# Second half's tokens kept as bf16 rows and transposed by DMA on the way back, and weight pieces rounded by ScalarE in two passes

## What was changed

The normalised tokens of half 1 are already made once as f32 rows (token on partition) by `normalise_fp32`, for their peaks. The change keeps these: GpSimd issues one DMA for each 128 tokens that casts them to bf16 rows in DRAM, and SyncE reads them back with four DMA transposes, of 512 tokens by 1024 channels each, into the regions of `R[2]` in which the blocks lay before. The first (`xn_load(3)`) is issued early in K of half 0, the others where `xn_load` stood. `xt_load`, `xn_store`, `centre_tile`, `normalise_tile` and the two rows that they needed are gone. The first pieces of the FFN weight and the first K results now wait for the row stores, since they share memory. `SUM_AT` is moved by 4 groups at its start, with a closer step. In `quant_pass` two passes (add a large constant, then the sign of what is left after subtracting it) stand in place of four.

```diff
-SUM_AT = [first(0, SK) + 8 + 4 * p for p in range(NKEYS)]
+SUM_AT = [first(0, SK) + 12 + (7 * p) // 2 for p in range(NKEYS)]
-PASS_AT = {QUANT_AT[k] + i: (k, i) for k in range(NDVE, 32) for i in range(4)}
-QUANTISED = {QUANT_AT[k] + (0 if k < NDVE else 3): k for k in range(32)}
+PASS_AT = {QUANT_AT[k] + i: (k, i) for k in range(NDVE, 32) for i in range(2)}
+QUANTISED = {QUANT_AT[k] + (0 if k < NDVE else 1): k for k in range(32)}
-XN_AT = {first(0, SK) + 5 + 3 * i: i for i in range(16)}
-XN_AT.update({first(0, SV) + 2 + 3 * i: 16 + i for i in range(16)})
+TURN_AT = first(0, SK) + 2
+KEEP_AT = {n + 2: a for n, a in MOM_AT.items()}
-    xn1_d = nc.dram_tensor("xn1", [3, 128, 4096], TOKENS, kind="Internal").ap()
+    xn1_d = nc.dram_tensor("xn1", [HALF, D], TOKENS, kind="Internal").ap()
...
# SyncE
         def xn_load(k):
-            for key in d_xs[0:4] if k == 0 else d_xs[4:6]:
-                e.wait_ge(key, 32 if k == 0 else 64 * k)
-            e.wait_ge(p_mm, at(0, 2 * NQ - 1, (1, 6, 7)[k]) + 1)
-            e.dma_start(out=R16[2][:, k * 4096:(k + 1) * 4096], in_=xn1_d[k]
-                        ).then_inc(d_xl[k], 16)
+            t, half = ((0, 1), (1, 0), (1, 1), (0, 0))[k]
+            for key in d_xs[4 * t:4 * t + 4]:
+                e.wait_ge(key, 16)
+            if k < 3:
+                e.wait_ge(p_mm, at(0, 2 * NQ - 1, (1, 6, 7)[k]) + 1)
+            e.dma_start(out=R16[2][:, k * 4096:(k + 1) * 4096].rearrange(
+                "p (c n) -> p c n", n=512),
+                in_=xn1_d[t * 512:(t + 1) * 512, half * 1024:(half + 1) * 1024],
+                transpose=True).then_inc(d_xl[k], 16)
         def piece_load(p):
             if p < 3:
                 e.wait_ge(v_pk[1], 8)
+                for key in d_xs[5:8]:
+                    e.wait_ge(key, 16)
             if n == 28:
                 store_cols(0)
-                e.wait_ge(d_cols[0], 64)
-                load_row(BA, NEGMEAN, 1, d_BA)
-                load_row(BB, RSTD, 1, d_BB)
             if n == 30:
                 e.wait_ge(v_pk[1], 8)
-                for i in range(8):
-                    xt_load(i)
                 store_cols(1)
                 for p in range(3):
                     piece_load(p)
-            if n in XN_AT and XN_AT[n] < 8:
-                xt_load(XN_AT[n] + 8)
-            if n in XN_AT and 15 <= XN_AT[n] < 29:
-                ...
-            if n in XN_AT and XN_AT[n] >= 8:
-                xn_store(XN_AT[n])
+            if n == TURN_AT:
+                xn_load(3)
...
# TensorE, first Q group of half 1
-                        e.wait_ge(v_xn, 8)
+                        e.wait_ge(d_xl[3], 16)
...
# VectorE: normalise_tile(i) and its 32 calls are gone
# VectorE and ScalarE, first K results of half 0
+                if r == 0 and h == 0:
+                    for key in d_xs:
+                        e.wait_ge(key, 16)
...
# ScalarE, quant_pass
             e.wait_ge(a_wq, done)
-            if i == 1:
-                e.activation(buf, buf, AF.Relu, bias=consts[:, 1:2], scale=-1.0
-                             ).then_inc(a_wq, 1)
-            elif i == 2:
-                e.activation(buf, buf, AF.Relu, bias=consts[:, 2:3], scale=-1.0
-                             ).then_inc(a_wq, 1)
-            else:
-                if b >= 1:
-                    e.wait_ge(d_q[j], 16 * b * (2 if j < 2 else 1))
-                e.activation(quad[j], buf, AF.Identity, bias=consts[:, 3:4]).then_inc(a_wq, 1)
+            if b >= 1:
+                e.wait_ge(d_q[j], 16 * b * (2 if j < 2 else 1))
+            e.activation(quad[j], buf, AF.Sign, bias=consts[:, 1:2]).then_inc(a_wq, 1)
...
# GpSimd
-        def centre_tile(i):
-            ...
+        def keep_rows(a):
+            e.wait_ge(a_xf[1], a - 7)
+            e.dma_start(out=xn1_d[(a - 8) * 128:(a - 7) * 128, :], in_=xsub(a)
+                        ).then_inc(d_xs[a - 8], 16)
         for n, (h, stg_, ob, t) in enumerate(GROUPS):
-            if n in XN_AT:
-                centre_tile(XN_AT[n])
+            if n in KEEP_AT:
+                keep_rows(KEEP_AT[n])
```

More of the change, by code:

```diff
@@ L300, in build_nc @@
     rows_d = nc.dram_tensor("rows", [4 * T], F32, kind="Internal").ap()
-    NEGMEAN, RSTD, QFACTOR, YSCALE = range(4)
+    NEGMEAN, _, QFACTOR, YSCALE = range(4)
     st = ExitStack()
@@ L337, in build_nc @@
     wsc = sb("wsc", [128, 4], F32)
-    consts = sb("consts", [128, 4], F32)
+    consts = sb("consts", [128, 2], F32)
     nmax = sb("nmax", [128, 4, 4], F32)
@@ L360, in build_nc @@
     KVx = KVf.rearrange("p (b k c) -> p b k c", k=2, c=256)
[L361 to L365, removed]
     wf_keys = [KVx[:, 20 + 4 * i:24 + 4 * i, 1, :] for i in range(3)]
@@ L398, in build_nc @@
     d_mask = sem("d_mask")
-    d_xs = [sem(f"d_xs{i}") for i in range(6)]
+    d_xs = [sem(f"d_xs{i}") for i in range(8)]
     a_wq = sem("a_wq")
-    d_xl = [sem(f"d_xl{i}") for i in range(3)]
+    d_xl = [sem(f"d_xl{i}") for i in range(4)]
     d_as = [sem(f"d_as{i}") for i in range(3)]
@@ L422, in build_nc @@
     d_S = sem("d_S")
-    d_xt = [sem(f"d_xt{i}") for i in range(11)]
     d_wf = [sem(f"d_wf{i}") for i in range(9)]
@@ L434, in build_nc @@
     v_xt = sem("v_xt")
-    v_xn = sem("v_xn")
     v_wa = sem("v_wa")
@@ L468, in build_nc @@
     g_norm = sem("g_norm")
-    g_xn = sem("g_xn")
     g_d = sem("g_d")
@@ L507, in wf_in @@
         return d_wf[5 + p % 2], 16 * ((32 - NEARLY) // 4 + (p - 32) // 2 + 1)
[L509 to L518, removed]
     def piece_src(p):
@@ L593, in quantised @@
     def quantised(k):
-        return (v_wq, 2 * k + 2) if k < NDVE else (a_wq, 4 * (k - NDVE) + 4)
+        return (v_wq, 2 * k + 2) if k < NDVE else (a_wq, 2 * (k - NDVE) + 2)
     def kv_out(h, r, i, t):
@@ L649, in load_row @@
                         ).then_inc(key, 16)
[L651 to L668, removed]
-        def xn_load(k):
-            for key in d_xs[0:4] if k == 0 else d_xs[4:6]:
-                e.wait_ge(key, 32 if k == 0 else 64 * k)
-            e.wait_ge(p_mm, at(0, 2 * NQ - 1, (1, 6, 7)[k]) + 1)
-            e.dma_start(out=R16[2][:, k * 4096:(k + 1) * 4096], in_=xn1_d[k]
-                        ).then_inc(d_xl[k], 16)
+        def xn_load(k):
+            t, half = ((0, 1), (1, 0), (1, 1), (0, 0))[k]
[7 more added lines that the diff above has]
+                transpose=True).then_inc(d_xl[k], 16)
         def mixed_store(k):
@@ L703, in piece_load @@
                 e.wait_ge(a_wa, NEARLY)
-            elif p == NEARLY + 1:
-                e.wait_ge(v_xn, 32)
             elif p in (NEARLY + 2, NEARLY + 3):
@@ L806, in sync_prog @@
                     piece_load(p)
-            if n in XN_AT and XN_AT[n] < 8:
-                xt_load(XN_AT[n] + 8)
-            if n in XN_AT and 15 <= XN_AT[n] < 29:
-                i = XN_AT[n]
-                for k in (16, 17, 18) if i == 15 else (i + 3,):
-                    xt_load(k)
-            if n in XN_AT and XN_AT[n] >= 8:
-                xn_store(XN_AT[n])
+            if n == TURN_AT:
+                xn_load(3)
             if n == at(0, 2 * NQ - 1, 1):
@@ L849, in sync_prog @@
             if n == at(1, 2 * NQ - 1, 5):
+                e.wait_ge(d_cols[0], 64)
                 e.wait_ge(d_cols[1], 64)
@@ L1120, in tensor_prog @@
         e.wait_ge(d_identh, 16)
-        e.wait_ge(g_init, 6)
+        e.wait_ge(g_init, 4)
         e.wait_ge(d_mask, 16)
@@ L1209, in factor_columns @@
             e.transpose(colsT[:, 32:64], cols[:, 32:64]).then_inc(v_ct, 1)
[L1211 to L1221, removed]
         def all_sums():
@@ L1286, in quad_out @@
             if r == NQ and h == 0 and m in (6, 7):
-                e.wait_ge(v_xn, 16)
                 e.wait_ge(a_wa, NKEYS)
-                for key in d_xs[0:4]:
-                    e.wait_ge(key, 32)
             if m == 5:
@@ L1327, in quant_weight @@
                 e.wait_ge(d_q[j], 16 * b * (2 if j < 2 else 1))
[L1328 to L1332, removed]
             e.tensor_scalar(quad[j], wf_buf(p), wsc[:, 2:3], None,
@@ L1408, in quantise_tile @@
             if s == 0:
-                e.wait_ge(d_BB, 32 + 16 * h)
+                e.wait_ge(d_BB, 16 + 16 * h)
                 e.wait_ge(p_mm, last(1, SV) + 1 if h == 0 else last(0, SO) + 1)
@@ L1549, in vector_prog @@
                 weight_sum(*which)
-            if n in XN_AT:
-                normalise_tile(XN_AT[n])
             if n == WS_AT - 1:
@@ L1646, in quad_out @@
                 e.wait_ge(*((v_pk[1], 8) if h == 0 else (p_av, NBATCH)))
+            if r == 0 and h == 0 and m == 3:
+                for key in d_xs:
+                    e.wait_ge(key, 16)
             if r == NQ and h == 0 and m == 3:
-                e.wait_ge(v_xn, 16)
                 e.wait_ge(a_wa, NKEYS)
-                for key in d_xs[0:4]:
-                    e.wait_ge(key, 32)
             if m == 3:
@@ L1665, in quant_pass @@
             p, j, b = k + 32, J_ORDER[k % 4], k // 4
-            done = 4 * (k - NDVE) + i
```

(5 more changed lines are left out.)

## What the kernel has to compute

```python
x = layernorm-input [2, 8192, 2048]                  # f32
xn = _layernorm(x, axis=-1)
# attention over the 16 heads of ONE token (scores are 16 x 16 per token)
q = apply_rope((xn @ wq.T).reshape(b, s, 16, 128), inv_freq)
k = apply_rope((xn @ wk.T).reshape(b, s, 16, 128), inv_freq)
v = (xn @ wv.T).reshape(b, s, 16, 128)
scores = jnp.einsum('bshd,bstd->bsht', q, k) / jnp.sqrt(128.0)
attn = jnp.einsum('bsht,bstd->bshd', softmax(scores), v).reshape(b, s, 2048) @ wo.T
# FFN with ternary weights and int8 tokens
w_scale = jnp.maximum(jnp.mean(jnp.abs(weight)), 1e-06)
w_quant = jnp.clip(jnp.round(weight / w_scale), -1.0, 1.0)
a_scale = jnp.clip(jnp.max(jnp.abs(xn), axis=-1, keepdims=True), 1e-08, None)
x_quant = jnp.clip(jnp.round(xn * (127.0 / a_scale)), -127.0, 127.0)
ffn = jnp.einsum('bsi,oi->bso', x_quant, w_quant) * (w_scale * (a_scale / 127.0))
out = x + attn + ffn
```

## The kernel as it stood

| what | value |
|---|---|
| measured time, median of 3 runs | 1188.96 us (1183.8 to 1189.11) |
| span of the profiled execution, slowest core | 1180.1 us |
| spans of the 8 cores | 1156.7 to 1180.1 us |
| TensorE busy | 1097.7 us (93%) |
| VectorE busy | 792.0 us (67%) |
| ScalarE busy | 453.5 us (38%) |
| GpSimd busy | 379.4 us (32%) |
| DMA moved, mean rate | 221.65 MB, 188 GB/s |

### Profiler output for the unedited kernel

One profiled execution on the slowest core, in us unless ns is written; L12 is line 12 of the kernel. 1 busy time (PEld: TensorE's weight loads), 2 busy tenths in 40 slices (PEclk: granted clock), 3 DMA queues, 4 the chain that ended last, 5 costly groups with the idle time before them and its releaser, 6 DMA issues.

```text
span 1180.1 us, 20044 instructions; the slowest of 8 cores (1156.7 to 1180.1 us)
## 1 busy us (share of the span) xinstructions
PE 1097.7 (93%) x5580; PEld 520.3 (44%) x5662; DVE 792.0 (67%) x1251; ACT 453.5 (38%) x1016; POOL 379.4 (32%) x426
## 2 busy tenths in 40 slices
PE   4899968998989999799899998999999999999997
PEld 2444433443434555344344444555544444444443
DVE  5568855675664559685555563888888459777944
ACT  5655412322225875437777754555510000000000
POOL 0011122433332333221111112556535454442444
PEclk9999998999999999989999999999999999999999
DMA  9599598999989867669999978864446999744685
GB/s 255 123 216 243 102 183 194 209 173 206 202 184 229 201 144 171 161 146 191 211 232 215 232 164 205 224 129 91 126 152 222 293 220 229 153 107 144 203 270 161
DMA packets 99418, 221.65 MB, mean 188 GB/s; under 512 B 10224, under 2 KB 23536, under 8 KB 96496
## 3 DMA queue, kind: packets, MB, share of 16 engines
q1 hardware_dynamic: 71664, 153.25, 41.9%
q0 software_dynamic: 27648, 67.12, 37.5%
HBM read 249.66 MB, written 37.78 MB: 244 GB/s over the span
## 4 chain that ended last, share of the span: by engine, by line
PE 51%; DMA 20%; DVE 9%; issue 9%; SPq 3%; POOL 3%; ACT 3%; DVEq 1%; POOLq 0%; ACTq 0%
PE mm L951 20%; PE mm L1010 7%; PE sc L1010 6%; PE mm L1060 4%; PE sc L1060 4%; DMA BA<-wf 3%; DMA wfq<-BB 3%; DMA xn<-S 3%; PE tr L1010 3%; PE av L1010 3%; POOL G L1832 2%; DMA KV<-x 2%; PE tr L1060 2%; DMA G<-xr 2%; DMA G<-wf 1%
## 5 line engine op out<-in xcount | busy, mean ns | idle before, releaser
L951 PE MATMUL mm<-R,W 128*128 128x512 bf16 x2021 | 454.1, 382 | 3.6 <-DMA W<-wq 1.3
L951 PEld LDWEIGHTS mm<-R,W 128*128 128x128 f16 x2048 | 198.3, 98 | 232.3 <-issue 9.1
L1705 ACT ACTIVATE G<-sc,nmax 128x128 f16<-128x128 f32 x256 | 90.4, 367 | 108.8 <-DVE nmax L1374 108.8
L1010 PE MATMUL mm<-R,W 128*128 128x512 bf16 x532 | 123.2, 383 | 4.7 <-ACT KV L1653 2.8
L1815 POOL TENSOR_TENSOR G<-G,rsum 128x512 f16<-128x512 f16 x64 | 68.7, 1074 | 155.7 <-DVE rsum L1383 150.0
L1845 POOL TENSOR_TENSOR KV<-KV,G 128x512 f32<-128x512 f32 x51 | 67.1, 1315 | 97.2 <-DVE G L1485 69.8
L1010 PE MATMUL sc<-R,W 128*128 128x512 bf16 x401 | 91.8, 379 | 1.2 <-DVE W L1273 0.4
L1724 ACT ACTIVATE G<-sc 128x512 f32<-128x512 f32 x6 | 3.6, 597 | 214.2 <-PE sc L1060 214.2
L1010 PEld LDWEIGHTS mm<-R,W 128*128 128x128 f16 x544 | 53.2, 98 | 69.1 <-issue 7.5
L1411 DVE TENSOR_TENSOR G<-G,BB 128x512 f32<-128x512 f32 x64 | 60.3, 942 | 33.4 <-POOL G L1832 33.1
L1797 POOL DMA_DIRECT2D W<-wk x52 | 28.0, 539 | 147.1 <-PE av L1010 43.2
(11 more groups left out here) (188 smaller groups left out, 1648.3 us busy)
## 6 DMA issues: line engine op xcount, KB each, us to landing
W<-wfq SPq DMA_DIRECT2D x56, 512.0 KB, 5.2
KV<-xr SPq DMA_DIRECT2D x68, 256.0 KB, 5.4
KV<-x SPq DMA_DIRECT2D x16, 1024.0 KB, 11.7
W<-wq POOLq DMA_DIRECT2D x32, 512.0 KB, 10.3
W<-wo POOLq DMA_DIRECT2D x32, 512.0 KB, 7.7
G<-wf SPq DMA_DIRECT2D x30, 512.0 KB, 8.1
W<-wv POOLq DMA_DIRECT2D x54, 256.0 KB, 8.5
W<-wk POOLq DMA_DIRECT2D x52, 256.0 KB, 8.2
```

The source lines that it names most:

```text
L951: m = e.matmul(mm[mm_bank(n)][:], wt, mov, start=(c == 0), stop=(c == KC - 1))
L1010: last_ = e.matmul(bank, factor(h, r, kind)[:, c * 128:(c + 1) * 128], mov, start=(c == 0 and m in (1, 2, 5)), stop=(c == 7), skip_group_c ...
L1705: m = e.activation(Abuf[b % 3][:, j * 128:(j + 1) * 128], sc[b % 2][:, j * 128:(j + 1) * 128], AF.Exp, bias=nmax[:, n % 4, j:j + 1], accum ...
```

## Forecast, written ahead of the run

TensorE, busy 93% of the span, was taken as the bound. Gains of 14.2 (wait), 3 (clock), 3 (block loads and stores) and 2 us (rounding) made 22, less 3: 1188.96 - 19 = 1170 us, range 1154 to 1187.

## Timing with the edit

Run time went up by 1.8%.

The changed kernel takes 1211.26 us (median of 5 runs, 1196.16 to 1234.06) where the kernel before takes 1183.8 us beside it (1178.75 to 1189.11). The ratio is 1.018 with a 95% interval of 1.0104 to 1.0256: the change makes the kernel slower by 1.8%. The forecast was 1170 us, in 1154 to 1187.

What follows compares the result with a forecast made beforehand.

Steps and rivals of the forecast that it cites:

- these reads back to cost what they cost before: Transposes reading half 1's tokens back: the forecast sum gave them no term; only its slower case priced them, at 20 us each.
- the wait of 14.2 us for ScalarE in K of half 0: At 168 to 182 us TensorE loses 14.2 us; claimed to vanish, or nearly, with the block loads gone.
- 19 us net: Whole kernel: 22 us of gains less 3 us taken back, so 1188.96 - 19 = 1170 us.
- the 2 us for the rounding passes: Halving the rounding passes relieves ScalarE where TensorE hardly waits: a gain of 2 us.
- the 3 us taken back for the row stores: In K of half 0, 3 us remain of the first wait: the last row store must land before first K results.
- The way to a slower kernel: Last two transposes, 20 us each in turn, hold the fifth Q group about 22 us; clock drops: 1195 us.
- all slower endings together: Whole kernel: slower by over 0.5%, chance 0.11.

## Afterwards

### Why the prediction was wrong

The forecast was 1170 us, 1.6% faster, and the kernel came out 1.8% slower. The main cause is the four DMA transposes that bring the tokens back. With them replaced by plain loads of the same bytes, and all else of the change kept, the kernel took 1170.44 us where the kernel before took 1188.56 us (ratio 0.9842, 0.9783 to 0.99). The early transpose adds 1.2 to 1.7% to that, by the chip, and the three late ones some 1.7 to 1.8%. The step of the forecast that failed is that it took these reads back to cost what they cost before.

- **That the wait of 14.2 us for ScalarE in K of half 0 would go: right.** It came from SyncE, which issued eight block loads before the weight pieces. With them gone the pieces are asked for at 150.1 us in place of 167.7 us, the first absolute sum starts with no wait, and TensorE has none for it on any core.
- **That 19 us net would be gained by what the change removes: right in size, 18.8 us** (1.58% of 1188.56 us), measured with plain loads in the transposes' place, and 12 to 26 us by the interval. On the slowest core of that run TensorE is busy for all of 150 to 200 us, where it was busy for 35.5 of 50 us before, and for all of 260 to 300 us, where it was 36.9 of 40. Two terms of the sum missed and nearly cancel: the 2 us for the rounding passes (next point), and the 3 us taken back for the row stores, for which no core waits. So that the total came this close is in part luck.
- **That the halved rounding passes would give 2 us: nothing.** Put alone into the kernel before they gave a ratio of 0.999 (0.9957 to 1.0024). ScalarE is busy 52 us less, but TensorE hardly waited for it, and 18.4 us came back as waits for the store of an earlier piece, against 2.2 us before. The term was small.
- **That the reads back cost what they cost before: the step that failed.** The sum had no term for them. A 1 MB transpose took 43.3 us in K of half 0, and the 256 KB weight loads beside it 25.5 us in place of 8.9. VectorE then had no weight to sum, and TensorE waited 15.9 us on the slowest core, 9.2 to 22.6 us on all. The three late ones made TensorE wait 28.6 us at the first Q group of half 1 on that core, 6.2 to 28.6 us on all. The early transpose, with 200 us of slack, isn't mentioned in the prediction at all: its own reader doesn't wait, but the reader of another load does. The Trainium skill, page "DMA: Bandwidth & Descriptors", section "Issuing engines are not separate DMA queues", says that transfers started by different engines run on the same 16 DMA engines and interleave. The traces agree: GpSimd's weight loads slowed as soon as SyncE's transpose was in flight.
- **The way to a slower kernel was named, with two things off.** It was told as 20 us for a transpose, 22 us of wait at the fifth Q group, 1195 us in all, and all slower endings together were given a chance of 0.11. The late transposes took up to 42.0 us, and the wait, 28.6 us on the slowest core, came earlier: in the middle of the first group, for the first of the three, which has only some 13 us between its issue at 357.05 us and its use. By the time that one landed the backlog of weight loads had cleared, and the last of the three landed in 8.2 us. The slower ending also has a second half, the wait in K, that the sentence lacked, so that even its 1195 us fell short of the 1211.26 us.
- **Why a transpose took so long is shown too.** With the Q weight loads beside the late transposes cut from 2048 to 32 columns, the three landed in 6.0 to 13.5 us on all eight cores, while the early one of the same run, with its neighbours whole, took 59.4 us. It is the mixture with the weight loads issued by GpSimd that is slow; pieces of the FFN weight, loaded by SyncE in plain form, stood beside the quick transposes too. In the changed kernel a stretch of 20 us in which both were queued moved 106 GB/s at a DMA share of 1.66, against 243 GB/s at 0.91 before. What it is in the mixture (the cast in the weight loads, their bytes, turns between queues) was not tried and stays open. The small packets alone don't do it: from 340 to 430 us the slowest core had 12657 of under 512 B in the changed kernel and 13878 in the run with the quick transposes.

The waits also cost clock. The eight matmuls after each wait ran at 0.45 us each, the rate of the 1.2 GHz level, where a matmul of a full-speed group takes 0.23 us. The granted clock was 0.50 from 380 to 400 us while TensorE stood still.

One part of the difference is not explained. In the profile of the changed kernel the granted clock between 60 and 140 us is below 1.00 on six of the eight cores, 0.93 on two of them, with TensorE never waiting; the slowest core ran 347 matmuls of the projection there against 372 before, about 5 us. The mean hides two levels: the clock is 1.00 in most of that stretch and 0.81 in parts of it, as these lines of the slowest core show.

```profile
85.00:90.00 5.00, 5.00 (x21) 2.08 (x20) 5.00 (x3) 4.74 (x5) 1.06 (x2) 0.81 0.99 251
110.00:115.00 5.00, 5.00 (x20) 2.07 (x19) 3.68 (x8) 2.05 (x3) 1.05 (x2) 0.81 1.06 293
125.00:130.00 5.00, 5.00 (x25) 2.29 (x24) 2.46 (x6) 1.58 (x4) 1.58 (x3) 1.00 1.08 134
```

It shows again in another run of the changed kernel and in the one with the late transposes alone, both on one chip, with more such stretches after 580 us. It doesn't show in three other kernels with the same row stores, which ran on another chip. On the chip that shows it, the kernel before was timed but not profiled; its mean clock was low there too, 0.95 to 0.97 on four of the cores, where it has 0.98 to 1.00 on the other chip. So the chip seems to have a part in it; whether the row stores have one is open. The price of 1.7% for the early transpose and the gain of 1.6% with no transposes come from the chip where no profile shows the dip between 60 and 140 us.

### What to carry to other kernels

Price a transfer also by what it does to the transfers beside it: ask which engine waits for the neighbours, even when nobody is in a hurry for the transfer itself. Fewer bytes are no gain by themselves: 7 MB fewer went with a loss here, since the new transfers and their neighbours slowed each other. And if DMA transposes are wanted in a stretch full of weight loads, look for a gap in that traffic (the transposes landed in time with it thinned; a whole kernel built so was not tried). Lead alone does not do: the early transpose had some 200 us of it and still cost 1.2 to 1.7%.

### What the runs showed of the hardware that was not expected

- A DMA transpose of 512 tokens by 1024 channels (1 MB of bf16) landed in 6.0 to 13.5 us with hardly any Q weight load beside it. In K of half 0, with the weight loads whole, it took 35.3 to 63.1 us over all cores and runs. The quickest of all, 6.0 us from issue to landing, is 1,048,576 B / 6.0 us = 175 GB/s. The Trainium skill, page "Advanced Engine Details and Errata", section "X-Bar Transpose (TRN2)", has transposes as fast as regular DMAs, with 350 to 400 GB/s to be expected; no transpose of these runs came near that, and the measurement decides.
- The loads beside the transpose suffered too: 256 KB weight loads went from 8.9 to 25.5 us. Beside a plain load of the same 1 MB they landed in 10.2 us, though that plain load took 26.6 us itself.
- SyncE was held while it issued a transpose: 27.87 us for the early one on the slowest core, and 4.8 to 7.6 us with the Q weight loads thinned, where a plain load in a transpose's place took 0.5 to 5.2 us over the eight cores. What stands behind it in SyncE's order (here the next weight pieces, issued at 180.03 us) starts that much later.
- For the same work the granted clock differed between profiles: from 60 to 140 us, before any transpose is issued, it was 0.91 to 0.98 on all cores in two profiles on one chip and 1.00 on all cores in three profiles on another, with TensorE busy all the time. The lower means are made of stretches at 0.81.
